# A top-k threshold search over transposed maxima, two bits per step, with the feed of batch 0 in two forms

**Trace summary.** How to read it: one execution, slowest core, us unless ns; L and a number is a source line. 1 busy time by engine, 2 the same in 40 slices (tenths; PEclk the granted TensorE clock), 3 DMA queues, 4 the chain that set the end, 5 groups by cost and what they waited for, 6 DMA issues and landing times.

```text
span 3708.4 us, 60367 instructions
## 1 busy us (share of the span) xinstructions
PE 3172.5 (86%) x16608; PEld 1481.3 (40%) x16608; DVE 3036.1 (82%) x6274; ACT 2802.4 (76%) x6027; POOL 1550.9 (42%) x2971
## 2 busy tenths in 40 slices
PE   5999799988878889988899998899889988656578
PEld 3334233322334334443334443454444544324467
DVE  3889588899968888889988889988888988664268
ACT  4889588888778879988879988759888678325146
POOL 2210022200146415662036651466566865436854
PEclk8999699999989999999999999999999999658789
DMA  6421022531171112271212261121611240201022
GB/s 195 136 70 46 29 73 80 79 41 24 24 36 22 21 30 37 39 28 25 39 29 41 38 18 26 35 52 36 36 30 34 54 35 13 14 13 17 28 70 75
DMA packets 261788, 163.72 MB, mean 44 GB/s; under 512 B 167051, under 2 KB 240971, under 8 KB 257355
## 3 DMA queue, kind: packets, MB, share of 16 engines
q1 hardware_dynamic: 255307, 158.50, 26.4%
q0 software_dynamic: 6144, 1.37, 0.5%
HBM read 111.86 MB, written 47.86 MB: 43 GB/s over the span
## 4 chain that ended last, share of the span: by engine, by line
DVE 26%; PE 26%; ACT 24%; issue 17%; POOL 4%; SPq 1%; DMA 1%; ACTq 0%; DVEq 0%; POOLq 0%
ACT AB L772 18%; DVE JK L903 16%; PE CP L531 7%; PE DP L535 7%; ACT E L790 5%; PE BP L611 2%; PE PV L624 1%; PE PV L625 1%; DVE SPr L903 1%; PE PV L479 1%; PE BP L479 1%; DVE XT L1079 1%; DVE msk L935 1%; DVE fst L1043 1%; SPq L1441 1%
## 5 line engine op out<-in xcount | busy, mean ns | idle before, releaser
L903 DVE CUSTOM_DVE_ANT_0 JK<-DP,AB 128x1024 bf16<-128x1024 f32 x2048 | 2447.6, 1222 | 370.9 <-ACT AB L772 172.4
L772 ACT ACTIVATE AB<-CP 128x512 f32<-128x512 f32 x4096 | 2230.3, 598 | 357.1 <-PE CP L531 293.6
L531 PE MATMUL CP<-KS,QS 128*128 128x512 f16 x4096 | 1429.8, 388 | 113.8 <-DVE XT L851 23.2
L535 PE MATMUL DP<-KS,QS 128*128 128x512 f16 x4096 | 1244.5, 386 | 94.8 <-DVE SPr L903 79.6
L531 PEld LDWEIGHTS CP<-KS,QS 128*128 128x128 f16 x4096 | 392.9, 97 | 911.5 <-ACT AB L772 756.7
L1256 POOL TENSOR_TENSOR SCR<-E 128x307 f16<-128x307 f32 x866 | 595.7, 706 | 367.1 <-ACT E L790 352.6
L535 PEld LDWEIGHTS DP<-KS,QS 128*128 128x128 f16 x4096 | 346.1, 98 | 455.4 <-DVE SPr L903 232.1
L790 ACT ACTIVATE E<-BP 128x307 f32<-128x307 f32 x827 | 361.8, 438 | 121.6 <-PE BP L611 119.4
L1187 POOL TENSOR_TENSOR msk<-msk 128x96 bf16<-128x96 bf16 (+3 forms) x516 | 141.8, 275 | 699.6 <-DVE msk L930 672.6
L624 PE MATMUL PV<-E,VF 128*128 128x307 bf16 x1024 | 325.0, 318 | 19.4 <-POOL SCR L1256 19.4
L611 PE MATMUL BP<-QT,KA 128*128 128x307 f16 x827 | 248.0, 300 | 97.7 <-ACT cntb L778 40.7
(11 more groups left out here) (297 smaller groups left out, 2784.2 us busy)
## 6 DMA issues: line engine op xcount, KB each, us to landing
KS<-KTC SPq DMA_DIRECT2D x256, 128.0 KB, 5.0
QS<-QSC SPq DMA_DIRECT2D x512, 64.0 KB, 2.3
KA<-KTC SPq DMA_DIRECT2D x128, 128.0 KB, 4.2
QN<-SCR SPq DMA_DIRECT2D x16, 544.0 KB, 3.4
SCR<-in_L_attn_x SPq DMA_DIRECT2D x16, 512.0 KB, 6.6
KTC<-SCR SPq DMA_DIRECT2D x32, 256.0 KB, 2.1
QSC<-SCR SPq DMA_DIRECT2D x32, 256.0 KB, 2.4
AO<-zero SPq DMA_DIRECT2D x2, 4096.0 KB, 22.2
```

Source lines behind the costliest of these rows:

```text
L531: pe.matmul(o, qs, ks[j][:, 1, :], start=True, stop=True).then_inc(sc_c, 1)
L535: r = pe.matmul(o[:, 512 * j:512 * j + 512], qs, ks[j][:, 0, :], start=True, stop=True)
L772: act.activation(AB[p % 3][:, 512 * j:512 * j + 512], BANK["C%d" % j], ACT.Abs).then_inc(ab_full, 1)
L903: dve.tensor_tensor_reduce(out=JK[p % 2][:], in0=BANK["D%d" % u], in1=AB[p % 3][:], scale=1.0, scalar=-3.0e38, op0=ALU.add, op1=ALU.max, a ...
```

**Starting point.**

| what | us |
|---|---|
| time, median of 3 | 3714.98 (3714.13 to 3716.28) |
| the profiled execution | 3710.62, span 3708.4 |
| TensorE busy | 3172.5 (86%) |
| VectorE busy | 3036.1 (82%) |
| ScalarE busy | 2802.4 (76%) |
| GpSimd busy | 1550.9 (42%) |

**Task.**

```python
# L0_attn, B=2, L=4096, D=256, H=16, DH=16, U=307
scores = einsum('bhqd,bhkd->bhqk', q, k) * scale
sparsity = scores.max(axis=-1) - scores.mean(axis=-1)
_, top_idx = jax.lax.top_k(sparsity, U)          # 307 of 4096 queries per head
attn = softmax(q_sel @ k * scale); out_sel = attn @ v
out = zeros_like(q).at[bi, hi, top_idx].set(out_sel)
x = layernorm(x + (out @ Wo + bo))
# then a feed-forward part with a shift by one token, per token
r = sigmoid(xr @ W_r.T); k = square(relu(xk @ W_k.T))
x = layernorm(x + r * (k @ W_v.T))
```

**Modification.** The maxima of a group are transposed once, so that 16 partitions hold one head (flip). Each of 16 steps then tests three limits at once, counts along the free dimension with an accumulating comparison, adds up each head's 16 partitions by one matmul, and sets two bits (one bit in the first step). The result is transposed back (cut). Slots between the parts are fewer in all, the count and its use stand in one slot, and ScalarE's copies and GpSimd's folding are gone. Behind the main loop a background step goes beside each attention step. The feed of batch 0 changes to the late form at that point, after its pipeline has drained.

```diff
+DIGITS = [(30, 1)] + [(s, 3) for s in range(28, -1, -2)]
 def select(g):
-        for r in range(31):
-            copy = not tail[0] and g > 0
-            gaps = 0 if tail[0] else 3
-            yield [("bit", g, r - 1, last), cmp] if r else [cmp]
-            for _ in range(gaps):
-                yield []
-            yield [("cnt", g, r, bank(), copy)]
-            if gaps:
-                yield []
+        gaps = 0 if tail[0] else 1
+        yield [("flip", g, bank())]
+        for i in range(len(DIGITS)):
+            yield [("cmp", g, i)]
+            for _ in range(3 * gaps):
+                yield []
+            bk = bank()
+            yield [("cnt", g, i, bk), ("digit", g, i, bk)]
+        yield [("cut", g, bank())]
...
-                step.append(("st", g, hl, kc, bank(), "D" if tail[0] and kc % 3 else "G"))
+                step.append(("st", g, hl, kc, bank(), "D" if tail[0] and kc % 2 else "G"))
...
-    def feed(b, late):
-        for k in range(NT + 9):
+    def feed(b):
+        t0 = 0
+        while t0 < NT:
+            late, t1, k = tail[0], NT, t0
+            while k < t1 + 9:
+                if tail[0] != late and k < t1:
+                    t1 = k
...
         for _ in range(1 if s else 2):
-            step = next(att, None)
-            plan.extend(step or next(back, None) or [])
+            plan.extend(next(att, None) or [])
+        plan.extend(next(back, None) or [])
...
+            def cmp(g, i):            # VectorE
+                for j in range(w):
+                    r = dve.tensor_scalar(hits[j][0:rows, :], ST[0:rows, :], limits[0:rows, j:j + 1], None, ALU.is_ge,
+                                          ALU.add, accum_out=cnt3[0:rows, j:j + 1])
+            def digit(g, i, bank):
+                dve.wait_ge(sel_pe, SEL0[g] + 2 + i)
+                dve.scalar_tensor_tensor(out=old[:, 1:1 + w], in0=BANK[bank][0:rows, 0:w], scalar=float(U),
+                                         in1=limits[0:rows, 0:w], op0=ALU.is_ge, op1=ALU.mult).then_inc(sel_cnt, 1)
+                r = dve.reduce_max(new[:, 0:1], old[:, 0:1 + w], mybir.AxisListType.X)
+                last[0] = seq.mark(dve.tensor_tensor(test[0:rows, 0:3], new[:, 0:1].bitcast(I32).broadcast_to([rows, 3]),
+                                                     steps[0:rows, i + 1, :], ALU.bitwise_or))
...
-    for step in feed(1, True):
+    for step in feed(1):
```

More of the change, by code:

```diff
@@ L28 @@
 HEAD0 = [sum(n for _, _, n in GROUPS[:g]) for g in range(len(GROUPS) + 1)]
-SEL0 = [34 * g + HEAD0[g] for g in range(len(GROUPS))]
+SEL0 = [21 * g + HEAD0[g] for g in range(len(GROUPS))]
+DIGITS = [(30, 1)] + [(s, 3) for s in range(28, -1, -2)]
 NP = 2 * NT
@@ L73, in tokens @@
             for k in range(2):
-                yield [("xt", b, c, k, "C%d" % k)] + ([("xload", b, c + 4)] if k and c < 4 else [])
+                yield [("xt", b, c, k, "C%d" % k if fast else bank())] + ([("xload", b, c + 4)] if k and c < 4 else [])
         yield [("kbar", b, bank())]
@@ L116, in select @@
         n = GROUPS[g][2]
+        gaps = 0 if tail[0] else 1
         yield [("sel", g)]
-        for r in range(31):
-            copy = not tail[0] and g > 0
-            gaps = 0 if tail[0] else 3
-            cmp = ("cmp", g, r, "D" if tail[0] else "G")
-            yield [("bit", g, r - 1, last), cmp] if r else [cmp]
-            for _ in range(gaps):
-                yield []
-            last = copy
-            yield [("cnt", g, r, bank(), copy)]
-            if gaps:
-                yield []
-        yield [("bit", g, 30, last), ("thr", g)]
-        for _ in range(gaps):
+        for _ in range(3 * gaps):
+            yield []
+        yield [("flip", g, bank())]
+        for _ in range(gaps):
+            yield []
+        for i in range(len(DIGITS)):
+            yield [("cmp", g, i)]
+            for _ in range(3 * gaps):
+                yield []
+            bk = bank()
+            yield [("cnt", g, i, bk), ("digit", g, i, bk)]
+        for _ in range(3 * gaps):
+            yield []
+        yield [("cut", g, bank())]
+        for _ in range(3 * gaps):
             yield []
@@ L133, in select @@
         yield [("rank1", g, bank())]
-        for _ in range(gaps + 1):
+        for _ in range(4 * gaps):
             yield []
@@ L182, in attend @@
                 yield [("otr", g, j // NT, bank()), ("put", g, j // NT)]
-    def feed(b, late):
-        for k in range(NT + 9):
[L186 to L200, removed]
+    def feed(b):
[5 more added lines that the diff above has]
+                    t1 = k
+                step = []
+                for n in range(9, -1, -1):
+                    t = k - n
+                    if t0 <= t < t1:
+                        if n in (1, 2, 4, 7):
+                            step.append(("f%d" % n, b, t, bank(), late))
+                        elif n == 6:
+                            yield step + [("f6", b, t, bank(), late)]
+                            step = [("f6k", b, t, bank(), late)]
+                        else:
+                            step.append(("f%d" % n, b, t, late))
+                        if n in (8, 7, 6, 4, 2, 0):
+                            yield step
+                            step = []
+                yield step
+                k += 1
+            t0 = t1
     def background():
@@ L217, in background @@
         done.add("v1")
-        yield from feed(0, False)
+        yield from feed(0)
     def attention():
@@ L335, in attention_rwkv @@
         SPr = sb("SPr", [128, NT, 8, 2])
-        SS = [sb(f"S{g}", [128, NT, n]) for g, (_, _, n) in enumerate(GROUPS)]
+        SB = [sb(f"S{g}", [128, 2, n, 16]) for g, (_, _, n) in enumerate(GROUPS)]
+        SS = [v[:].rearrange("p u h t -> p u t h") for v in SB]
         slotf = sb("slotf", [128, NT, 8])
@@ L340, in attention_rwkv @@
         msk3 = sb("msk3", [128, NT, 8], BF16)
-        cand = sb("cand", [128, 8], I32)
-        vbit = sb("vbit", [128, 8], I32)
+        cnt3 = sb("cnt3", [128, 4], BF16)
+        same = sb("same", [128, 8, 16], BF16)
+        steps = sb("steps", [128, len(DIGITS), 3], I32)
+        test = sb("test", [128, 4], I32)
+        best = sb("best", [128, 2, 4])
         need = sb("need", [128, 8])
-        cntb = sb("cntb", [128, 8])
+        ST = slotf[:].rearrange("p t h -> p (t h)")
+        hits = [m[:].rearrange("p t h -> p (t h)") for m in (msk, msk2, msk3)]
         sloti = sb("sloti", [128, NT, 8], I32)
@@ L394, in attention_rwkv @@
         sc_c, sc_d, ab_full, rowmax, cap = (sem(n) for n in ("sc_c", "sc_d", "ab_full", "rowmax", "cap"))
-        sel_cmp, sel_tree, sel_pe, sel_cnt, sel_m = (sem(n) for n in ("sel_cmp", "sel_tree", "sel_pe", "sel_cnt", "sel_m"))
+        sel_thr = sem("sel_thr")
+        sel_st, sel_cmp, sel_pe, sel_cnt, sel_m = (sem(n) for n in ("sel_st", "sel_cmp", "sel_pe", "sel_cnt", "sel_m"))
         sel_sl, sel_f, sel_ob, sel_tk, sel_oa, sel_ix = (sem(n) for n in (
@@ L416, in attention_rwkv @@
         el_of = {"G": el_g, "D": el_d}
+        late_of = {k: i for i, k in enumerate(token[1:3] for token in plan if token[0] == "f4" and token[4])}
+        switch = {b: min(t for a, t in late_of if a == b) for b in range(NB) if any(a == b for a, _ in late_of)}
         wraw = {"k": W2["k"][:], "q": QS[:, 0:1024].bitcast(F32).rearrange("p (k n) -> p k n", k=2),
@@ L537, in main, with flip, cnt, cut @@
                 owed["D%d" % u] = ((rowmax, p + 1),)
-            def cnt(g, r, bank, copy):
-                n = GROUPS[g][2]
+            def flip(g, bank):
+                rows = 16 * GROUPS[g][2]
                 o = claim(bank)
[L542 to L545, removed]
+                pe.wait_ge(cap, g + 1)
+                for j in range(2):
+                    i = pe.transpose(o[0:rows, 128 * j:128 * j + 128],
+                                     SB[g][:, j, :, :].rearrange("p h t -> p (h t)"), ident[:])
                 i.then_inc(sel_pe, 1)
-                owed[bank] = ((sel_cnt, 31 * g + r + 1),)
+                owed[bank] = ((sel_st, g + 1),)
+            def cnt(g, i, bank):
+                rows, w = 16 * GROUPS[g][2], DIGITS[i][1]
+                o = claim(bank)
+                pe.wait_ge(sel_cmp, 16 * g + i + 1)
+                pe.matmul(o[0:rows, 0:w], same[:].rearrange("p j q -> p (j q)")[0:rows, 0:rows], cnt3[0:rows, 0:w], start=True,
+                          stop=True).then_inc(sel_pe, 1)
+                owed[bank] = ((sel_cnt, 16 * g + i + 1),)
+            def cut(g, bank):
+                rows = 16 * GROUPS[g][2]
+                o = claim(bank)
+                pe.wait_ge(sel_thr, g + 1)
+                pe.transpose(o[:, 0:rows], best[0:rows, 0, 0:1].broadcast_to([rows, 128]), ident[0:rows, 0:rows]).then_inc(
+                    sel_pe, 1)
+                owed[bank] = ((sel_m, 5 * g + 2),)
             def masks(g):
@@ L689, in f7 @@
                 owed[bank] = ((f_o1, k + 1),)
```

(105 more changed lines are left out.)

**Outcome.** Change in run time: -2.8%.

The changed kernel takes 3609.75 us (median; 3606.14 to 3612.68) against 3714.56 us before. The ratio is 0.9717, with a 95% interval of 0.97 to 0.9734: 105 us faster. The profiled execution has a span of 3604.3 us.

The account below looks back on a forecast made before the run. The prediction took the main scoring loop, about 3158 us with VectorE busiest, as the bound. From 3715 us it took 97 (attention) and 90 (feed) and added 30 (longer loop): 3558, near 3560 us, range 3505 to 3630.

Parts of the forecast that it names:

- the two main sources of the gain: After the main loop: less attention left, 97 us saved, and the feed of batch 0 no longer alone, 90 us net.
- The end's attention shrinks to 185 us, saving 97 us.: After the main loop: earlier searches leave fewer attention steps, so attention there falls from 282 to about 185 us.
- The count of 160 steps in the end: Attention after the main loop: five heads, 160 steps, stay for the end instead of about 248.
- its own prices: Attention steps in the end: 1.3 us each with a search beside them; 0.95 us used for those without.
- The feed of batch 0 beside attention puts back perhaps 10 us.: After the main loop: the feed standing alone goes, removing about 100 us; interleaving it with attention returns perhaps 10.
- Slots freed earlier in the loop take about six feed tiles.: Main loop: freed slots take about six of the ten batch 0 feed tiles that stood alone after attention.
- The rest run in the late form: After the main loop: the remaining batch 0 feed tiles run in the late form, interleaved with attention.
- The loop gets 30 us longer: 10 for the search and 20 for the feed tiles.: Main loop: 10 us more for search digits over six groups, 20 us for six more feed tiles at 3 us each.
- its strongest way to the slow side: Search digits: VectorE waits for TensorE's queue, 2.3 us in each of 96, 220 us, ending at 3780 us; held unlikely.

**Why the kernel came out 105 us faster and not 155 us.**

The prediction was 3560 us (3505 to 3630); the kernel takes 3610 us. The direction and the two main sources of the gain were right. The sum wasn't: it took 97 us off attention in the end and 90 us off the feed, and put 30 us on the main loop, 157 us in all. By the traces attention in the end got 112 us shorter by itself, the feed of batch 0 58 us net, the loop grew by 59 us and the feed of batch 1 by 7 us, 104 us in all.

The main cause is that work that stood in the thinly used end moved beside other work. Two parts carry it, each shown by a run. Stretching the search of the changed kernel to about its old number of steps put 87 attention steps back into the end and cost 69 us (3678.4 us). Letting the feed of batch 0 run beside attention in the kernel before, with nothing else changed, gained 60 us (3657.6 us); in the changed kernel, where less attention is left, putting the feed back behind attention cost 26 us (3635.3 us). A third part, which the prediction and the description of the change left out, gained 39 us: the transposes of batch 1's input no longer take the two PSUM banks of the loop's scores (3649.0 us with that undone). Against these stands the new search, which makes the main loop dearer. These sizes are of single parts undone and don't add up to the 105 us.

That the time fell inside the range is in part luck. Without the gain that the prediction didn't name the kernel takes 3649 us, outside it; the unnamed gain of 39 us made up for part of the dearer loop.

**"The end's attention shrinks to 185 us, saving 97 us."** The count of 160 steps in the end was exact; the old plan leaves 241 there and not 248. With the feed kept behind it attention takes 161 us, 112 us less than the 273 us before. The split was wrong: the prediction put 95 steps beside a search at 1.3 us each and the rest at 0.95 us, and the plan has 38 beside a search. With 38 x 1.3 + 122 x 0.95 its own prices give 165 us. With the feed beside it attention takes 219 us, a gain of 54 us; that difference belongs to the next step.

**"The feed of batch 0 beside attention puts back perhaps 10 us."** This step failed. It put back 58 us in the changed kernel (161 to 219 us) and 56 us in the old one (273 to 329 us). About half of the 58 us arises in the first 83 us of the end, where GpSimd is busy for 76 us (92%): the feed tiles begun in the loop drain in the old form, which works on GpSimd, and attention's subtraction wants that engine too. Behind that stretch GpSimd is busy for 57 of 86 us and TensorE for 60, so no engine is full, and attention is slowed all the same. There an attention step waits in turn for TensorE, ScalarE, and GpSimd or VectorE, and feed steps stand between in their queues; that this chain is the cause is argued, and no run shows it.

**"Slots freed earlier in the loop take about six feed tiles."** Wrong. The same slots were then used by attention: 45 statistics instructions of the feed, two for each finished tile, ran before the loop's end against 44 before. So the whole gain of the feed came from the end. All of the time in which it stood alone, 116 us by the trace and not 105, went. "The rest run in the late form" is wrong too: of the 13 tiles unfinished at the loop's end only four did (the late form leaves the elementwise work to VectorE and ScalarE).

**"The loop gets 30 us longer: 10 for the search and 20 for the feed tiles."** The 20 us for feed tiles stand for nothing: both plans start 25 tiles in the loop. The loop got 59 us longer although the transposes took about 40 us off it, so the rest of the change added about 100 us. This is the term with the largest error. The held bank accounts for 58 us of kernel time: a count fills the only spare PSUM bank beside attention, VectorE reads it behind its next maxima, and attention's matmul waits for the bank with everything behind it. In one such place attention's matmul waited 1.81 us in TensorE's queue, and with attention's step put ahead of the count the kernel takes 3551.2 us. The Trainium skill, in "PSUM — Partial Sum Buffer", section "Engine vs sequencer instructions", says that the queues of ScalarE, VectorE and GpSimd are strict FIFO and that matmuls start in program order. The trace agrees: the next scores' matmul, which needed another bank, started 0.41 us behind attention's, at 3043.93 us.

The prediction named a wait in the count's step as its strongest way to the slow side and gave it 220 us in all 96 digits: VectorE would wait for TensorE. VectorE waited for a count's matmul 7.3 us in the whole trace. The wait that came was on the other side: TensorE waited for VectorE, in the 29 places where attention stood beside a count, 54.8 us by the trace. The prediction asked only whether VectorE would wait.

The second part is VectorE's work. A comparison with its sum takes 469 ns, 0.40 us from start to start, and each search does 46 of them. A fourth one per digit cost 25 us in all (3634.4 us), so the three cost 72 to 80 us in the loop by that slope. The old rounds of one bit cost too, about 0.7 us of VectorE each for 31 rounds. Of the remaining 40 us or so the 81 attention steps that moved into the loop are worth about 20 us, an estimate from the traces: a step with attention alone takes 1.42 and 1.40 us in the two kernels, an empty one 1.15 and 1.17 us. How the rest divides between the new digits, the old rounds and the index work of one more group inside the loop wasn't separated. The table in the Trainium skill, "VectorE: DVE Perf Modes", section "The TRN2 errata — SBUF-src ops pay a fixed extra latency per instruction", gives 58 cycles plus the elements over a mode's speed-up. With a speed-up of 1 that is by estimate 327 ns for 256 elements at 0.96 GHz. The same section says that the measured fixed part is nearer 150 cycles, by estimate 423 ns. Here the instruction takes 469 ns and the next starts after 0.40 us, nearer the second than the first.

Left open: the form that the feed of batch 0 changes to was not tried alone. Alone behind attention the rest of the feed took 96 us in the changed kernel (12 tiles, 8 in the old form and 4 in the late one) and 116 us in the kernel before (14 tiles, all in the old form), which is too mixed to price the form. Not tried alone either: in the end half of attention's subtractions are VectorE's in the changed kernel and two thirds in the one before; GpSimd has the others.

**What to carry to other kernels.**

When a search or any serial chain gates other work, its length in plan slots matters as well as its instruction time: here the fewer slots were worth 69 us and the comparisons cost 72 to 80 us. Count the slots that it frees and who takes them, since one kind of work takes them from another. Before putting a small result into a shared PSUM bank, ask when its reader comes up in its own queue and which matmul wants the bank next: here a bank held over one VectorE instruction of 1.2 us stopped TensorE's queue for 1.8 us, and reordering two entries of the plan removed it. Half idle engines don't make work put beside a chain of several engines free; here it gave back about half of what it saved or more. Read the busy times by stage before counting on idle time: GpSimd was busy for 79% of the 219 us together and for 92% of the first 83 us.

**What the runs showed of the hardware that was not expected.**

The accumulating comparison of 256 float32 values takes a median of 471 ns on 96 and 80 partitions, 467 ns on 64 and 48, and 462 ns on 32, with an accumulator read of 73 to 81 ns behind it. The granted clock of TensorE in the end is 0.68 while attention runs alone with its searches in the old kernel, 0.83 with the feed beside fewer attention steps in the changed one, and 0.73 for the same attention steps with the feed kept behind; the stretches with the feed of batch 0 alone have 0.70 to 0.71, those of batch 1 0.94 to 0.95. Where transposes took the scores' banks the stretch 400 to 440 us was granted 0.50, the lower of the two levels (1.2 GHz), and 0.91 without that.
